# A transformer layer with attention and experts: statistics of the next item a stage earlier, a second buffer for the normalized input, Wo's bias by TensorE, another order in the first linear layer

## The edit

- The normalized input `xn` has two buffers, used in turn; the sorted rows and the experts' outputs lie in the one that the item before has left. `xnbo`, `fill_bo` and `residual_attn` are gone; the sum after Wo takes `xn` itself, and TensorE adds the bias by a matmul of a constant against `bo3`, which holds it in float16 parts.
- The statistics of the norm after next (`c1_stage`, the power of `rstd`, `xn_shift`) move from steps 1 to 4 into the end of the second linear layer; ScalarE normalizes from step 1, where it was step 5. Its transposes go one a step over steps 14 to 17, where they were two a step over 14 and 15.
- The last output tile is written in steps 2 and 3, where it was step 1.
- In the first linear layer `maxima` stands ahead of `gelu_low`, and `routing_tiles` and `routing_experts` are called later.
- `load_x` is issued ahead of the sorted loads; `load_sorted` waits for the sum of the item before, and no more for the residual's transfers.
- The residual's transfers are issued at steps 18 and 26, where it was 13 and 21.

```diff
-    XN_AT = 5
+    XN_AT = 1
...
-    RES_AT = XN_AT + T
-    assert RES_AT < XT_AT and XT_AT + 2 < QK_AT
+    RES_AT = 18
+    assert XN_AT + T <= XT_AT and XT_AT + 3 <= QK_AT and XN_AT + T <= RES_AT
...
-        xn = sb("xn", [P, T, D], F32)
-        xnbo = sb("xnbo", [P, T, D], F32)
+        xn2 = [sb(f"xn{i}", [P, T, D], F32) for i in range(2)]
+        bo3 = sb("bo3", [P, D], F16)
+        rows16 = sb("rows16", [P, P], F16)
         res_r = sb("res_r", [P, T, D], F32)
...
-        xs = xn[:, 0:2 * RUN, :]
-        ys = xn[:, 2 * RUN:T, :]
+        def xn(b):
+
+            return xn2[b % 2]
+
+        def xs(b):
+
+            return xn2[(b + 1) % 2][:, 0:2 * RUN, :]
+
+        def ys(b):
+
+            return xn2[(b + 1) % 2][:, 2 * RUN:T, :]
+
         bvb = g32[:, 0, 0:D].rearrange("p (c q) -> p c q", c=DC)
...
-            def fill_bo(b):
-                sp.dma_start(xnbo[:, :, :], bc[:, 0:1, :].broadcast_to([P, T, D])).then_inc(bo_in.sem, 16)
-
             def load_sorted(b, g):
                 if g == 0:
                     sp.wait_ge(scat.sem, scat.at(b, 16 * T))
-                    sp.wait_ge(xnbo_in.sem, xnbo_in.at(b, 16))
-                    sp.wait_ge(res_x.sem, res_x.at(b, 16))
+                    if b:
+                        sp.wait_ge(r1.sem, r1.at(b - 1, T))
                 if g >= 2:
...
             def sorted_tiles(b, x_next=True):
+                if x_next:
+                    load_x(b + 1)
                 load_sorted(b, 0)
                 load_sorted(b, 1)
                 for i in range(NT):
...
-                    if i == 2 and x_next:
-                        load_x(b + 1)
 
...
-                    sp.wait_ge(r1.sem, r1.at(b, T))
-                    fill_bo(b + 1)
                     sorted_tiles(b + 1, x_next)
                 store_out(b)
...
-            fill_bo(0)
             sorted_tiles(0)
...
+            step(nc.gpsimd.memset(rows16[0:W, :], 2.0 / W))
+            step(nc.gpsimd.memset(rows16[W:P, :], 1.0 / W))
             for r in (3 * HD, W + 3 * HD):
...
             def turn(b, last):
                 for k in range(STEPS):
                     band(b, k)
-                    if k == XN_AT - 2 and not last:
-                        rstd(b + 1, 0, ve0, rs0)
                     if k == RES_AT and not last:
                         residual_xn(b + 1)
                     if k == RES_AT + T and not last:
@@ -553,19 +555,20 @@
                 for hf in range(2):
                     rstd_half(b, hf)
                 if not last:
-                    residual_attn(b + 1)
                     send(b + 1)
                 residual_mlp(b)
                 for t in range(T):
+                    if t == T - 1 and b < NB - 2:
+                        rstd(b + 2, 0, ve0, rs0)
                     rstd(b, 2, ve2, rs2, t)
 
...
-            residual_attn(0)
             pool.wait_ge(xs_fill.sem, 16)
             send(0)
             pool.wait_ge(prep.sem, N_PREP_D)
+            rstd(1, 0, ve0, rs0)
             for b in range(NB - 1):
...
-                step(nc.vector.tensor_tensor(bc[:, 0], bc[:, 0], OB[1][:, 0:D], ALU.add))
+                step(nc.vector.tensor_tensor(BO, BO, OB[1][:, 0:D], ALU.add), True)
+                step(nc.vector.tensor_copy(bo3[:, :], BO), True)
+                for r in (slice(W // 2, W), slice(W, P)):
+                    step(nc.vector.tensor_tensor(BO[r], BO[r], bo3[r, :], ALU.subtract), True)
+                    step(nc.vector.tensor_copy(bo3[r, :], BO[r]), True)
+                r = slice(W, P)
+                step(nc.vector.tensor_tensor(BO[r], BO[r], bo3[r, :], ALU.subtract), True)
+                step(nc.vector.tensor_copy(bo3[r, :], BO[r]))
                 for c in range(DC):
...
-                nc.vector.tensor_tensor(n1[:, t, :], OB[t % 2][:, 0:D], xnbo[:, t, :], ALU.add).then_inc(r1.sem, 1)
+                nc.vector.tensor_tensor(n1[:, t, :], OB[t % 2][:, 0:D], xn(b)[:, t, :], ALU.add).then_inc(r1.sem, 1)
                 dve.wait_ge(r1.sem, r1.at(b, t + 1))
...
-                dve.wait_ge(xnbo_in.sem, xnbo_in.at(b, 16))
                 for s in range(T + 4):
...
-                return n1[:, t, :] if t < T - 1 else xs[:, 2 * RUN - 1, :]
+            def f_tile(b, t):
+
+                return n1[:, t, :] if t < T - 1 else xs(b + 1)[:, 2 * RUN - 1, :]
 
...
-            def f_out(b, t):
-                f = f_tile(t)
+            def f_centre(b, t):
+                f = f_tile(b, t)
                 nc.vector.scalar_tensor_tensor(out=f, in0=f, scalar=mv[:, 2, t, 0:1],
...
+            def f_add(b, t):
+                f = f_tile(b, t)
                 dve.wait_ge(f1.sem, f1.at(b, t + 1))
...
                 for u in range(2 * FC):
+                    if u in W1_STEPS and not last:
+                        maxima(b + 1, 2 + W1_STEPS.index(u))
                     gelu_low(b, u)
                     if u == 0:
                         if not last:
                             maxima(b + 1, 1)
                         for i in range(2, 4):
                             n1_low(b, i)
-                    if u == 1 and not last:
+                    if u == 2 and not last:
                         routing_tiles(b + 1)
-                    if u in W1_STEPS and not last:
-                        maxima(b + 1, 2 + W1_STEPS.index(u))
-                    if u == 2 and not last:
                         routing_positions(b + 1)
-                    if u == 3 and not last:
+                    if u == 5 and not last:
                         routing_experts(b + 1)
                 dve.wait_ge(y_in.sem, y_in.at(b, 16 * T))
...
-                    if t >= TH and b < NB - 2:
-                        for i in range(2 * (t - TH), 2 * (t - TH) + 2):
+                    if 3 <= t < T - 1 and b < NB - 2:
+                        for i in range(2 * (t - 3), 2 * (t - 3) + 2):
                             c1_tile(b + 2, i)
                     f_sum(b, t)
...
+                    if t == T - 2 and b < NB - 2:
+                        c1_stage(b + 2)
                     if last or t < T - 1:
-                        f_out(b, t)
+                        f_centre(b, t)
+                        f_add(b, t)
+                    if t == T - 1 and b < NB - 2:
+                        xn_shift(b + 2)
 
...
-                    if k == 1 and b:
-                        f_out(b - 1, T - 1)
-                    if k == XN_AT - 4 and not last:
-                        c1_stage(b + 1)
+                    if k == 2 and b:
+                        f_centre(b - 1, T - 1)
+                    if k == 3 and b:
+                        f_add(b - 1, T - 1)
                     if k == LEAD:
...
-                    if k == XN_AT - 1 and not last:
-                        xn_shift(b + 1)
-                    if XT_AT <= k < XT_AT + 2 and not last:
-                        for u in range(2 * (k - XT_AT), 2 * (k - XT_AT) + 2):
-                            xn_low(b + 1, u)
+                    if XT_AT <= k < XT_AT + 4 and not last:
+                        xn_low(b + 1, k - XT_AT)
                     if not last:
...
+            c1_stage(1)
+            xn_shift(1)
             assert done == N_PREP, done
...
+                if t == 2 * RUN - 1:
+                    act.wait_ge(f2.sem, f2.at(b - 1, 0))
+                if t == 2 * RUN:
                     for sent in y_st:
                         act.wait_ge(sent.sem, sent.at(b, 0))
-                nc.scalar.activation(xn[:, t, :], x_sb[:, t, :], ACT.Identity, bias=nm[:, 0, t:t + 1],
...
-                    if XT_AT <= k < XT_AT + 2 and not last:
-                        for u in range(2 * (k - XT_AT), 2 * (k - XT_AT) + 2):
-                            xn_high(b + 1, u)
+                    if XT_AT <= k < XT_AT + 4 and not last:
+                        xn_high(b + 1, k - XT_AT)
                 heads_out(b, G - 1, 1)
...
+                        nc.tensor.matmul(OB[t % 2][:, 0:D], rows16[:, :], bo3[:, :], start=True, stop=False)
                         for c in range(DC):
-                            mm = nc.tensor.matmul(OB[t % 2][:, 0:D], aT[:, t % 2, c, :], wo[:, c, :], start=(c == 0), stop=(c == DC - 1))
+                            mm = nc.tensor.matmul(OB[t % 2][:, 0:D], aT[:, t % 2, c, :], wo[:, c, :], start=False, stop=(c == DC - 1))
                         mm.then_inc(wo_ps.sem, 1)
...
-                    if XT_AT <= k < XT_AT + 2 and not last:
-                        for u in range(2 * (k - XT_AT), 2 * (k - XT_AT) + 2):
-                            xn_transposes(b + 1, u)
+                    if XT_AT <= k < XT_AT + 4 and not last:
+                        xn_transposes(b + 1, k - XT_AT)
                     if k >= LAG:
```

More of the change, by code:

```diff
@@ L125, in build @@
         c1c = sb("c1c", [P, FC], F32)
-        bc = sb("bc", [P, 6, D], F32)
+        bc = sb("bc", [P, 4, D], F32)
         iota8 = sb("iota8", [P, E], F32)
@@ L224, in build @@
         y_in = count("y_in", 16 * T)
```

(67 more changed lines are left out.)

## What the kernel has to compute

```python
xn = _layernorm(x, axis=-1)
# attention layer on xn
a = sliding_window_attn(xn, Wq, bq, Wk, bk, Wv, bv, Wo, bo)   # ends with: out @ Wo + bo
h = layer_norm(a + xn, g1, b1)
f = jax.nn.gelu(h @ W1 + c1) @ W2 + c2
attn_out = layer_norm(f + h, g2, b2)
# experts on xn
scores = jnp.einsum('bsh,eh->bse', xn, gate_w)
onehot = jax.nn.one_hot(jnp.argmax(scores, axis=-1), 8)
ffn_out = xn + jnp.einsum('bsef,bse->bsf', jnp.einsum('bsh,efh->bsef', xn, expert_w), onehot)
return x + attn_out + ffn_out
```

## Baseline

| | before |
|---|---|
| time, median of 3 | 1279.36 us |
| profiled execution, time | 1279.3 us |
| profiled execution, span | 1277.5 us |
| granted clock of TensorE, mean | 0.976 |
| TensorE (PE) busy | 1133.4 us, 89% |
| VectorE (DVE) busy | 897.4 us, 70% |
| ScalarE (ACT) busy | 727.4 us, 57% |
| GpSimd (POOL) busy | 678.9 us, 53% |
| PE, wait for the maxima (L748) ahead of scores (L1235) | 36.3 us, 36 times |

### One profiled run, no edit

How to read it: one execution, slowest core, us unless ns; L and a number is a source line. 1 busy time by engine, 2 the same in 40 slices (tenths; PEclk the granted TensorE clock), 3 DMA queues, 4 the chain that set the end, 5 groups by cost and what they waited for, 6 DMA issues and landing times.

```text
span 1277.5 us, 29771 instructions
## 1 busy us (share of the span) xinstructions
PE 1133.4 (89%) x11726; PEld 672.3 (53%) x11726; DVE 897.4 (70%) x2105; ACT 727.4 (57%) x1498; POOL 678.9 (53%) x856
## 2 busy tenths in 40 slices
PE   0535999999999999999999999999999999999887
PEld 0223446474557546484456646484466646475446
DVE  8663667786687766786587866787577866877455
ACT  1231676538573585638664485727764485726771
POOL 5402475618744476617745376616745287525951
PEclk9966999999999999999999999999999999999989
DMA  9495369344963369344893259433893349422110
GB/s 282 110 229 167 121 134 202 92 129 135 209 152 116 99 155 226 93 123 135 182 174 123 86 139 234 117 117 122 179 187 108 112 128 228 135 83 86 19 17 34
DMA packets 126218, 176.28 MB, mean 138 GB/s; under 512 B 11105, under 2 KB 95969, under 8 KB 122977
## 3 DMA queue, kind: packets, MB, share of 16 engines
q1 hardware_dynamic: 103168, 132.43, 36.7%
q0 software_dynamic: 22912, 41.95, 18.0%
HBM read 82.85 MB, written 85.07 MB: 131 GB/s over the span
## 4 chain that ended last, share of the span: by engine, by line
PE 52%; POOL 20%; ACT 9%; DVE 9%; issue 7%; DMA 3%; POOLq 0%; DVEq 0%; ACTq 0%
PE bank L1346 7%; PE bank L1243 5%; POOL xs_dram L529 5%; PE bank L1143 4%; PE bank L1144 4%; PE bank L1146 4%; PE bank L1437 3%; PE bank L1434 3%; PE bank L1433 3%; ACT pool L1026 3%; POOL pool L519 3%; POOL pool L522 3%; PE bank L1211 3%; PE bank L1235 2%; ACT pool L974 2%
## 5 line engine op out<-in xcount | busy, mean ns | idle before, releaser
L1026 ACT ACTIVATE pool<-bank 128x512 f32<-128x512 f32 x512 | 280.5, 607 | 82.0 <-PE bank L1243 79.9
L748 DVE TENSOR_REDUCE m_sb<-bank 128x2 f32<-128x384 f32 x512 | 258.8, 550 | 61.6 <-PE bank L1251 59.0
L494 POOL TENSOR_SCALAR_AFFINE_SELECT pool<-pool 128x512 f32<-128x512 f32 x256 | 195.4, 764 | 112.2 <-ACT pool L1026 111.7
L433 POOL TENSOR_TENSOR rs<-ve,neghalf 128x1 f32<-128x1 f32 x64 | 36.7, 574 | 271.1 <-DVE ve L822 271.1
L1346 PE MATMUL bank<-pool,v_a 128*32 128x256 f32 (+2 forms) x2560 | 155.7, 335 | 11.5 <-POOL pool L499 8.7
L1016 ACT ACTIVATE xn<-bank 128x256 f32<-128x256 f32 x120 | 46.0, 383 | 183.4 <-PE bank L1146 174.4
L1243 PE MATMUL bank<-q_s,k_s 128*128 128x256 f16 (+1 forms) x1024 | 139.9, 276 | 6.9 <-ACT pool L1026 3.8
L1235 PE MATMUL bank<-k_s,q_s 48*64 48x192 f16 x2048 | 94.5, 261 | 42.6 <-DVE m_sb L748 36.3
L499 POOL TENSOR_SCALAR_AFFINE_SELECT pool<-pool 128x512 f32<-128x512 f32 x200 | 130.2, 651 | 0.0
L836 DVE TENSOR_TENSOR pool<-bank,pool 128x512 f16<-128x512 f32 x128 | 88.1, 688 | 48.7 <-ACT pool L1039 48.0
L1433 PE MATMUL bank<-w_h,pool 128*128 128x256 f16 x512 | 115.7, 273 | 0.0
(11 more groups left out here) (174 smaller groups left out, 2438.0 us busy)
## 6 DMA issues: line engine op xcount, KB each, us to landing
pair_dram<-pool SPq DMA_DIRECT2D x96, 256.0 KB, 6.4
xn<-xs_dram SPq DMA_DIRECT2D x40, 384.0 KB, 3.8
ys_dram<-xn SPq DMA_DIRECT2D x120, 128.0 KB, 1.8
q_s<-pair_dram SPq DMA_DIRECT2D x32, 384.0 KB, 7.2
k_s<-pair_dram SPq DMA_DIRECT2D x32, 384.0 KB, 8.7
x_sb<-in_L_attn_x SPq DMA_DIRECT2D x8, 1024.0 KB, 6.2
res_dram<-in_L_attn_x SPq DMA_DIRECT2D x8, 1024.0 KB, 7.4
res_dram<-xn POOLq DMA_DIRECT2D x8, 1024.0 KB, 8.6
```

The source lines that it names most:

```text
L494: nc.gpsimd.affine_select(out=p, in_=p, compare_op=ALU.is_ge, fill=0.0, base=0, pattern=[[0, 4], [1, 2 * W]], channel_multiplier=-1).then_ ...
L748: nc.vector.tensor_reduce(m_sb[:, 4 * g + par:4 * g + 4:2, t], max_bank(j, par)[:, 0:2 * WIN].rearrange("p (h c) -> p h c", h=2), AX.X, AL ...
L1026: nc.scalar.activation(prob[:, (k + 2) % 3, par::2, :], score_bank(k, par)[:, :].rearrange("p (h q) -> p h q", h=2), ACT.Exp, scale=EXP_SC ...
```

## Expected

The prediction took TensorE as nearly full where the change acts, so added work there is paid in full and relief elsewhere pays only where TensorE idles. Sum: +8 -7 -1 -1 -2.5 = -3.5 us, so 1276 us, range 1263 to 1287.

## On the chip

New time over old: 1.0325, so slower.

| | before | after |
|---|---|---|
| time, median | 1278.56 us (10 runs) | 1320.88 us (9 runs, 1315.9 to 1327.71) |
| ratio, with its 95% interval | | 1.0325, 1.0302 to 1.0348 |
| profiled execution, span | 1277.5 us | 1320.7 us |
| granted clock of TensorE, mean | 0.976 | 0.962 |

The change makes the kernel 42.3 us slower. The medians of this table are of runs taken together after the prediction. The profile's busy times hardly move: VectorE, ScalarE and GpSimd do what they did, and TensorE gains 15 us, at a lower granted clock.

The account below looks back on a forecast made before the run.

Parts of the forecast that it names:

- VectorE's last output tile and its aggregation leave steps 1 and 2: Start of an item: this VectorE work leaves, part of relief expected to total 1.0 us an item, 7 us in seven.
- The gain in an item's first steps, 1.0 us: Early attention steps, where TensorE idles 0.8 us in 4 us: less work on other engines saves 7 us in seven items.
- The new matmul of the bias, 8 us: Full stage ending attention: one added 128x256 float16 matmul a tile, 64 costing 7 us, perhaps 9 with weight loads; booked +8.
- the 0.25 us each that the prediction feared for a slower kernel: Slower case, stage ending attention: new matmul takes 0.25 us instead of 0.12, item start gives back only half; 1287 us.
- earlier maxima only lengthen the wait at the end: First linear layer: the chain runs through positions, scatters and GpSimd, so earlier maxima gain just 0.2 us an item, 1 us.
- The spread transposes, a gain of 1 us: Transposes of the next item's input, spread over more steps: saves perhaps 1 us in all.
- The prologue, a gain of 2.5 us: Prologue: scatters no longer wait 5.0 us for the sum buffer's transfers, less about 2.5 us for seven new VectorE operations.

## Review

### Why the prediction was wrong

The prediction was 1276 us, and the kernel took 1320.88 us. The main cause is a transfer that the prediction didn't look at. The last tile's output sum moved from step 1 to step 3; SyncE stores the item's output when that sum is done, and in its queue the row maxima that step 8 of attention needs stood behind this store. The maxima then came 3.3 us too late, TensorE waited 22.6 us in seven items, and its granted clock fell to half behind the wait in six of them. With the maxima issued ahead of the store, and nothing else changed, the kernel took 1287.42 us: 33.5 of the 42.3 us. With the old order of the first linear layer as well it took 1283.5 us, and with the old schedule of the transposes too 1276.17 us. That this last time is the predicted one is luck: it is another kernel, and its parts differ from the prediction's sum, as the points below show.

Point by point:

- **"VectorE's last output tile and its aggregation leave steps 1 and 2"** was booked as relief alone. This is the step that failed. The same instruction releases the store. In the kernel before, SyncE issued the store 4.4 us after the item's first exponential (581.83 against 577.39), in the kernel after 6.8 us after it (594.95 against 588.16): 2.4 us later. Before, the maxima came just in time: by the trace's semaphore events the last of them had landed 0.05 to 0.9 us ahead of step 8's matmul, in items 1 to 7. The queue of item 3 in the kernel before:

```profile
581.83 0.39 SPq L374 DMA_DIRECT2D out<-res_r  x1
582.26 0.58 SPq L359 DMA_DIRECT2D max_dram<-mT  x1
586.51 1.13 SPq L365 DMA_DIRECT2D q_s<-max_dram  x2
```

  Moving that sum alone, in the kernel before, took it to 1299.81 us (+21 us); moving it back alone, in the kernel after, to 1296.72 us (-24 us).
- **The gain in an item's first steps, 1.0 us.** It was there: with the maxima issued ahead of the store, step 8's matmul started 11.46 us after the item's first exponential, and in the kernel before 12.45 us (589.84). But it made the wait longer, since the maxima don't come sooner with it. In item 3 the store was issued 2.35 us later, store and maxima took 0.85 us longer until they had landed, and the maxima were needed 1.0 us sooner; less 0.84 us in hand before, that is the 3.34 us that the trace shows. With the maxima ahead of the store, the old order of the first layer and the old transposes put back, it is seen: 54.3 us of steps in items 1 to 6, where it was 55.5, 1.2 us an item.
- **In the first item the gain is a loss.** There the statistics stand ahead of the steps, the engines' first bands wait for GpSimd's power, and the steps take 58.8 us instead of 54.6, with TensorE waiting up to 2.4 us and its clock falling. The power of the next item's statistics ran from 137.74 to 139.43 us, the first band right behind it, and TensorE's first matmul of the values waited 2.39 us for that band. This was read from the traces and not tried apart.
- **The new matmul of the bias, 8 us.** The mechanism was right and the size too high: the stage grew by 0.44 us in each of the first seven items, 2.7 us over all. The matmul stands 0.11 us ahead of its successor in the trace, eight of them 0.9 us an item; the 0.25 us each that the prediction feared for a slower kernel didn't come. In item 3 TensorE's busy time in the stage grew by 0.6 us (18.96 to 19.58) and its idle time shrank by 0.2 us; why the eight don't add their full 0.9 us stays open.
- **The first linear layer: "earlier maxima only lengthen the wait at the end".** The mechanism was right. The layer became 17.3 us shorter, the positions came no sooner (11.5 us after its start, 11.3 before), and the second layer took 30.3 us more. The gain of 1 us booked for it was in truth a loss: with the old order put back the kernel took 1312.82 us, 8.1 us less, and in a kernel that had the maxima ahead of the store it was 3.9 us less. The step left out is the clock, which now falls behind the wait of 2.6 us in five of seven items of the second layer, and had been full there before.
- **The spread transposes, a gain of 1 us.** This step failed too. One unit a step puts the third unit at step 16, and the first q and k matmul, which needs it, stands in step 17: TensorE waited 1.1 us an item there. In a kernel that already had the maxima ahead of the store and the old order of the first layer, going back to two a step took the time from 1283.5 to 1276.17 us: a cost of 7.3 us.
- **The prologue, a gain of 2.5 us.** The mechanism was right: the wait of 5.0 us for the sorted rows went, and TensorE's wait for the experts' low weights, which stand behind the new VectorE operations, grew from 6.2 to 9.1 us, 2.9 us where 2.5 was booked. That makes 2.1 us. The prologue of the traces became 6.7 us shorter, but the rest isn't the change's for certain: the kernel before had its clock at 0.50 from 127 to 133 us, and traces of kernels with the same new prologue show 135.2 to 138.4 us, the two longer ones with the clock at 0.50 for part of 118 to 126 us.
- **VectorE's tail in the second layer** wasn't in the sum, though the change moves the next norm's statistics there. With the old order of the first layer, the second takes 40.5 us an item, where it was 39.7: the trace has VectorE aggregate these statistics for 0.8 us ahead of the last experts' low parts, and TensorE waits 0.87 us for those. This was read from the trace and not tried apart.

A page of the Trainium skill bears on the main cause: "DMA: Bandwidth & Descriptors", in "Queues, rings and completion order", says that each DMA engine consumes the descriptors of a sequencer's ring in ring order. These traces agree: the row maxima took 5.09 us behind the 1 MB store, and 1.4 us (578.65 to 580.06) when they were issued ahead of it.

### What to carry to other kernels

Before an instruction is moved later, list who waits for it, and what stands behind each of those waits in the queue of a sequencer: a small transfer behind a large store inherits the store's wait and its length. A chain that arrives just in time (here 0.05 to 0.9 us ahead) shows no wait at all, so a missing line in the list of waits isn't slack; take the slack from the two times. And price a TensorE wait with what the clock takes afterwards, which in the steps here was nearly half as much again: 22.6 us of waits, and 31.8 us back in the steps when they went.

### What the runs showed of the hardware

The granted clock fell to 1.2 GHz after single waits of TensorE of 2.0 to 3.9 us, in programs that keep it 87 to 88% busy, and not after every one. In the kernel with the old order of the first layer alone, the same wait of 2.44 us ahead of step 8 was followed by a full clock in item 1 (steps 57.6 us) and by a fall in item 2 (59.0 us). In the kernel with the row maxima first, the 2.6 us wait of the second layer was followed by a full clock in items 0 to 2, 5 and 6 (second layer 42.5 to 43.1 us) and by a fall in items 3 and 4 (45.9 and 44.6 us). So the same wait cost 1.7 to 2.9 us more in some items than in others. With waits of at most 1.6 us in the steps (the output added in step 1), the clock stayed full in the steps of items 1 to 7. The Trainium skill ("TensorE: Matmul & The Clock Gate", "HAM oscillation — how this bites in real kernels") tells of a kernel that waits for data at each tile and starts each one at the slow clock; this case shows the same with one such wait in most items.
